# Rounding in the FP4 feed-forward of a three-layer block: the rounder made by ScalarE, its addition and subtraction moved from VectorE to GpSimd, and new orders of work

## What was changed

ScalarE makes the whole rounder in two passes: the square, and then a copy of it with the constant ROUND_BASE added, in place. The two passes that follow are plain additions and subtractions of two tensors. GpSimd makes them inside q_restore, and the sign of its block scale turns to positive; for three pieces (OWN: qx of pair 7, qh of tiles 13 and 15) VectorE makes them. The division of the weights' quotient on VectorE is put after the second pair's cross-attention normalisation. The order of steps of all four engines is new, with 27 filler matmuls instead of 25 at the start and 42 instead of 28 at the end.

```diff
@@ -65,6 +65,8 @@
 KEYS_DONE = (3, 5)
 LAST = PAIRS - 1
 
+OWN = ((7, 'qx'), (13, 'qh'), (15, 'qh'))
+
...
@@ -84,8 +86,8 @@
 l_kvT_psum l_kvT l_kv_psum l_kv l_oT_psum l_oT l_o_psum l_rz l_an l_anT_psum l_anT l_out_psum l_res l_done
 f7_norm f_stats f_mv f_pre f_pow f_norm f_xqT_psum f_xqT f_gate_psum f_up_psum f_tanh f_silu f_u f_h f_h_last f_hqT_psum f_hqT
 f_out_psum f_done f_stored
-qx_absmax qx_scale qx_nscale qx_rscale qx_y qx_square qx_t qx_q qx_done
-qh_absmax qh_scale qh_nscale qh_rscale qh_y qh_square qh_t qh_q qh_done
+qx_absmax qx_scale qx_nscale qx_rscale qx_y qx_square qx_rounder qx_t qx_q qx_own_t qx_own_q qx_done
+qh_absmax qh_scale qh_nscale qh_rscale qh_y qh_square qh_rounder qh_t qh_q qh_own_t qh_own_q qh_done
 """.split()
 
 
@@ -263,6 +265,12 @@
                 return fn[:, :], fy[:, 0:2 * D], fe[:, :], fsc[:, :, 0:XB]
             return fh[:, n % 2, :], hy[:, n % 2, 0:INNER], he[:, n % 2, :], hsc[:, n % 2]
 
+        def rounded(n, q):
+
+            if (n, q) in OWN:
+                return q + "_own", OWN.index((n, q)) + 1 - sum(k != q for _, k in OWN[:OWN.index((n, q))])
+            return q, sum((m, q) not in OWN for m in range(n + 1))
+
         def like(ap, other):
             if len(other.shape) == 2:
@@ -434,17 +442,28 @@
             def q_scale(n, q):
                 _, _, _, sc = quantised(n, q)
                 pool.wait_ge(sem[q + "_absmax"], n + 1)
-                pool.tensor_scalar(sc[:, 1, :], sc[:, 0, :], -SIXTH, -FLOOR if q == "qx" else -2 * FLOOR, ALU.mult,
-                                   ALU.min).then_inc(sem[q + "_scale"], 1)
+                pool.tensor_scalar(sc[:, 1, :], sc[:, 0, :], SIXTH, FLOOR if q == "qx" else 2 * FLOOR, ALU.mult,
+                                   ALU.max).then_inc(sem[q + "_scale"], 1)
 
             def q_back(n, q):
                 _, y, _, sc = quantised(n, q)
                 pool.wait_ge(sem[q + "_scale"], n + 1)
-                pool.wait_ge(sem[q + "_q"], n + 1)
+                done, count = rounded(n, q)
+                pool.wait_ge(sem[done + "_q"], count)
                 pool.tensor_tensor(blocks(y), blocks(y), over(sc[:, 1, :]), ALU.mult).then_inc(sem[q + "_done"], 1)
+
+            def q_add(n, q):
+                _, y, r, _ = quantised(n, q)
+                mine, count = rounded(n, q)
+                pool.wait_ge(sem[q + "_rounder"], n + 1)
+                pool.tensor_tensor(y, y, r, ALU.add).then_inc(sem[mine + "_t"], 1)
+                pool.wait_ge(sem[mine + "_t"], count)
+                pool.tensor_tensor(y, y, r, ALU.subtract).then_inc(sem[mine + "_q"], 1)
 
             def q_restore(n, q):
                 q_scale(n, q)
+                if (n, q) not in OWN:
+                    q_add(n, q)
                 q_back(n, q)
 
@@ -468,28 +487,27 @@
-            x_rstd(0); x_kblk(0); x_rstd(1); x_norm(1); x_kblk(1); x_rstd(2); x_res(0); x_norm(2); x_kblk(2)
-            x_res(1); x_rstd(3); x_kblk(3); x_norm(3); x_kblk(4); x_kblk(5); l_rstd(0); l_norm(0); w_round()
-            x_res(2); l_rstd(1); l_norm(1); x_kblk(6); x_rstd(4); w_back(); x_res(3); x_norm(4); x_kblk(7)
-            l_rstd(2); l_low(1); l_norm(2); x_kblk(8); x_rstd(5); l_low(2); x_norm(5); x_kblk(9); x_rstd(6)
...
-            q_restore(7, "qx"); f_h(13); q_restore(11, "qh"); q_divide(12, "qh"); q_divide(13, "qh")
-            q_restore(12, "qh"); q_restore(13, "qh"); q_divide(14, "qh"); q_divide(15, "qh")
-            q_restore(14, "qh"); q_restore(15, "qh")
+            x_rstd(0); x_kblk(0); x_kblk(1); x_rstd(1); x_norm(1); x_kblk(2); x_kblk(3); x_rstd(2); x_res(0)
+            x_norm(2); x_kblk(4); x_rstd(3); l_rstd(0); l_norm(0); x_norm(3); x_kblk(5); x_rstd(4); x_kblk(6)
+            x_res(1); x_kblk(7); x_norm(4); l_res(0); l_res(1); x_rstd(5); l_rstd(1); l_norm(1); w_round()
+            x_norm(5); x_rstd(6); x_res(2); w_back(); l_low(1); x_kblk(8); x_kblk(9); l_rstd(2); l_norm(2)
...
+            f_rstd(7); q_restore(11, "qh"); q_divide(7, "qx"); f_h(12); f_h(13); q_restore(7, "qx")
+            q_divide(12, "qh"); q_divide(13, "qh"); q_restore(12, "qh"); q_restore(13, "qh"); q_divide(14, "qh")
+            q_divide(15, "qh"); q_restore(14, "qh"); q_restore(15, "qh")
@@ -791,50 +809,51 @@
-            busy_first(8); x_v(0); x_k(0); busy_first(2); x_k(1); x_inT(0); busy_first(2); x_q(0); o_bias()
-            busy_first(1); x_inT(1); x_scores(0); busy_first(1); x_k(2); x_scores(1); x_probT(0); x_v(1); x_q(1)
...
-            l_feature(7, 6); f_xqT(5); l_feature(7, 7); l_kvT(15); l_feature(7, 8); f_gate(10); l_kv(15)
-            l_feature(7, 9); l_anT(6); f_up(10); l_out(6); l_oT(14); f_up(11); l_oT(15); f_hqT(7); busy_last(1)
-            l_o(7); f_gate(11); busy_last(3); l_anT(7); f_xqT(6); l_out(7); f_down(3); f_up(12); f_gate(12)
-            f_hqT(8); busy_last(2); f_hqT(9); f_up(13); f_gate(13); f_down(4); busy_last(2); f_hqT(10)
-            busy_last(3); f_xqT(7); busy_last(2); f_gate(14); f_up(14); f_hqT(11); f_gate(15); busy_last(8)
-            f_hqT(12); f_up(15); f_down(5); f_hqT(13); busy_last(5); f_down(6); f_hqT(14); busy_last(2)
-            f_hqT(15); f_down_last(14); f_down_last(15)
+            busy_first(8); x_k(0); x_v(0); busy_first(1); x_inT(0); x_k(1); x_q(0); busy_first(2); x_scores(0)
+            x_scores(1); busy_first(1); o_bias(); busy_first(1); x_inT(1); x_v(1); x_q(1); x_probT(0); x_k(2)
...
+            f_up(11); l_kvT(14); f_hqT(7); l_feature(7, 7); l_feature(7, 8); l_kv(14); f_gate(10)
+            l_feature(7, 9); l_kvT(15); f_gate(11); l_oT(14); f_down(3); l_kv(15); f_hqT(8); l_oT(15)
+            busy_last(3); l_o(7); f_xqT(6); l_anT(7); busy_last(2); l_out(7); f_hqT(9); f_gate(12); f_up(12)
+            f_down(4); f_gate(13); f_up(13); f_hqT(10); busy_last(4); f_hqT(11); busy_last(6); f_down(5)
+            f_xqT(7); busy_last(2); f_gate(14); f_gate(15); f_up(14); f_up(15); busy_last(5); f_hqT(12)
+            busy_last(5); f_hqT(13); busy_last(10); f_down(6); busy_last(2); f_hqT(14); busy_last(3); f_hqT(15)
+            f_down_last(14); f_down_last(15)
@@ -965,13 +984,14 @@
                 act.activation(fu[:, t % 2, :], up_bank(t)[:, 0:INNER], ACT.Copy).then_inc(sem["f_u"], 1)
 
             def q_square(n, q):
-                _, y, sq, _ = quantised(n, q)
+                _, y, r, _ = quantised(n, q)
                 act.wait_ge(sem[q + "_y"], n + 1)
-                if q == "qx":
-                    act.wait_ge(sem["qx_q"], n)
-                elif n > 1:
-                    act.wait_ge(sem["qh_q"], n - 1)
-                act.activation(sq, y, ACT.Square, scale=LIFT).then_inc(sem[q + "_square"], 1)
+                if n >= (1 if q == "qx" else 2):
+                    last, count = rounded(n - (1 if q == "qx" else 2), q)
+                    act.wait_ge(sem[last + "_q"], count)
+                act.activation(r, y, ACT.Square, scale=LIFT).then_inc(sem[q + "_square"], 1)
+                act.wait_ge(sem[q + "_square"], n + 1)
+                act.activation(r, r, ACT.Copy, bias=ROUND_BASE).then_inc(sem[q + "_rounder"], 1)
 
             def f_hqT(t):
@@ -1001,42 +1021,42 @@
-            x_v(0); x_k(0); x_inT(0); x_q(0); x_k(1); x_inT(1); x_exp(0); x_k(2); p_high(); x_q(1); x_exp(1)
-            x_pT(0); x_inT(2); x_pT(1); x_q(2); st_ones(); x_exp(2); x_onT(0); x_v(1); x_pT(2); x_exp(3); x_v(2)
...
-            l_kv(14); l_exp(7, 6); l_exp(7, 7); f_xqT(5); l_kvT(15); l_exp(7, 8); f_tanh(10); l_kv(15)
-            l_exp(7, 9); l_anT(6); f_u(10); q_square(8, "qh"); l_oT(14); f_u(11); l_oT(15); f_hqT(7)
-            q_square(6, "qx"); f_tanh(11); q_square(9, "qh"); l_anT(7); f_xqT(6); f_hqT(8); f_u(12)
-            q_square(10, "qh"); f_tanh(12); f_hqT(9); f_tanh(13); q_square(7, "qx"); q_square(11, "qh"); f_u(13)
-            f_hqT(10); f_xqT(7); f_tanh(14); q_square(12, "qh"); f_tanh(15); f_hqT(11); q_square(13, "qh")
+            x_k(0); x_v(0); x_inT(0); x_k(1); x_q(0); x_inT(1); x_exp(0); x_v(1); x_q(1); x_exp(1); x_k(2)
+            x_pT(0); x_pT(1); x_k(3); st_ones(); x_onT(0); p_high(); x_inT(2); x_exp(2); x_q(2); x_exp(3)
...
+            l_anT(6); q_square(8, "qh"); l_exp(7, 5); f_u(11); l_exp(7, 6); l_kvT(14); f_hqT(7); l_exp(7, 7)
+            l_exp(7, 8); f_tanh(10); l_kv(14); l_exp(7, 9); q_square(9, "qh"); l_kvT(15); f_tanh(11); l_oT(14)
+            l_kv(15); q_square(6, "qx"); l_oT(15); q_square(10, "qh"); f_hqT(8); l_anT(7); f_xqT(6); f_hqT(9)
+            q_square(11, "qh"); f_tanh(12); f_u(12); f_hqT(10); f_u(13); f_tanh(13); q_square(7, "qx")
+            f_hqT(11); f_xqT(7); q_square(12, "qh"); f_tanh(14); f_tanh(15); q_square(13, "qh")
@@ -1188,14 +1208,12 @@
                 dve.reciprocal(like(inverse, steps), steps).then_inc(sem[q + "_rscale"], 1)
 
             def q_round(n, q):
-
-                _, y, sq, _ = quantised(n, q)
-                dve.wait_ge(sem[q + "_square"], n + 1)
-                dve.scalar_tensor_tensor(out=y, in0=sq, scalar=ROUND_BASE, in1=y, op0=ALU.add,
```

(82 more changed lines are left out.)

152 lines of the change are left out of this document (54 added, 98 removed).

## The program it belongs to

```python
def fp4_quant_dequant(x):              # blocks of 16 along the last dim
    xb = x.reshape(shape[:-1] + (shape[-1] // BLOCK, BLOCK))
    scale = jnp.max(jnp.abs(xb), axis=-1, keepdims=True) / 6.0
    scale = jnp.maximum(scale, jnp.float32(1e-12))
    xn = xb / scale
    idx = jnp.searchsorted(_MID, jnp.abs(xn))
    q = _GRID[idx] * jnp.sign(xn) * scale      # grid 0, 0.5, 1, 1.5, 2, 3, 4, 6
    return q.reshape(shape)

def fp4_linear(x, w):
    return jnp.einsum('bsk,nk->bsn', fp4_quant_dequant(x), fp4_quant_dequant(w))

x = x + xattn(layernorm(x), ctx, ctx)          # 16 heads, causal softmax, Wo, bo
x = x + linear_attn(layernorm(x))              # elu(q @ proj) + 1, same for k
xn = layernorm(x)
h = silu(fp4_linear(xn, w_gate)) * fp4_linear(xn, w_up)
x = x + fp4_linear(h, w_down)
```

## The kernel as it stood

| | before |
|---|---|
| median of 3 runs | 260.06 us (257.39 to 260.25) |
| profiled execution | 259.48 us, span 257.5 us |
| TensorE matmul busy | 234.2 us (91%) |
| VectorE busy | 210.7 us (82%) |
| ScalarE busy | 193.5 us (75%) |
| GpSimd busy | 169.7 us (66%) |
| chain that ended last | TensorE 48%, VectorE 16%, issue 11%, ScalarE 9%, GpSimd 7% |

### Profiler output for the unedited kernel

The page is one execution under the profiler, slowest core; times in us unless marked ns, Lnnn a source line. Parts: engine busy times, 40 slices in busy tenths (PEclk is TensorE's granted clock), DMA queues, the critical chain, the costliest instruction groups (busy, mean ns, idle before and its releaser), DMA issues.

```text
span 257.5 us, 8516 instructions
## 1 busy us (share of the span) xinstructions
PE 234.2 (91%) x3193; PEld 171.2 (66%) x3200; DVE 210.7 (82%) x426; ACT 193.5 (75%) x340; POOL 169.7 (66%) x268
## 2 busy tenths in 40 slices
PE   7798779789999999999999999999998998887884
PEld 3355537566679879766888776777775786554363
DVE  5398944685989498698998988898999899799892
ACT  2388727689988979998997988978699979336421
POOL 5899991996492845667848892045765554878762
PEclk9999979999999999999999999999999999999999
DMA  7920004113140004110120113112003100000001
GB/s 219 404 94 3 1 4 93 33 43 71 43 94 4 3 3 95 31 43 3 43 46 3 42 35 84 33 36 49 23 3 89 37 20 3 4 18 23 0 23 41
DMA packets 8567, 12.48 MB, mean 48 GB/s; under 512 B 1872, under 2 KB 4816, under 8 KB 8400
## 3 DMA queue, kind: packets, MB, share of 16 engines
q1 hardware_dynamic: 8240, 11.62, 16.5%
q10 hardware_dynamic: 288, 0.33, 0.5%
HBM read 4.60 MB, written 1.05 MB: 22 GB/s over the span
## 4 chain that ended last, share of the span: by engine, by line
PE 48%; DVE 16%; issue 11%; ACT 9%; POOL 7%; SPq 4%; DMA 3%; POOLq 0%; DVEq 0%; ACTq 0%
PE XA L588 5%; PE LF L648 5%; PE LA L682 4%; PE LF L653 4%; PE LA L664 3%; PE XS L575 3%; SPq L291 3%; DVE hy L1194 3%; ACT ebuf L924 3%; DVE kp L1137 2%; PE XS L562 2%; PE FA L740 2%; DMA st<-low 2%; PE LA L672 2%; SPq L299 2%
## 5 line engine op out<-in xcount | busy, mean ns | idle before, releaser
L924 ACT ACTIVATE ebuf<-LF 128x1024 f32<-128x1024 f32 (+1 forms) x74 | 61.8, 841 | 7.8 <-PE LF L653 3.6
L1137 DVE SCALAR_TENSOR_TENSOR kp<-ebuf,LF 128x1024 f32<-128x1024 f32 (+1 forms) x38 | 36.9, 981 | 7.7 <-ACT ebuf L924 4.9
L1137 DVE SCALAR_TENSOR_TENSOR qp<-ebuf,LF 128x1024 f32<-128x1024 f32 (+1 forms) x36 | 34.9, 974 | 7.4 <-ACT ebuf L924 6.4
L391 POOL TENSOR_TENSOR kblk<-kT,con 128x512 f32<-128x512 f32 x31 | 32.4, 1066 | 3.5 <-ACT kT L862 3.5
L648 PE MATMUL LF<-pst,st 128*128 128x512 f32 x60 | 25.1, 483 | 1.2 <-DMA st<-low 0.5
L653 PE MATMUL LF<-st,pst 128*128 128x256 f32 x112 | 22.7, 315 | 1.8 <-DVE kp L1137 1.1
L444 POOL TENSOR_TENSOR hy<-hy,hsc 128x352 f32<-128x352 f32 x16 | 12.8, 800 | 14.4 <-DVE hy L1197 13.7
L423 POOL TENSOR_TENSOR fh<-fh,fu 128x352 f32<-128x352 f32 x14 | 13.3, 952 | 10.9 <-ACT fu L965 10.8
L653 PEld LDWEIGHTS LF<-st,pst 128*128 128x128 f32 x112 | 16.1, 189 | 5.7 <-issue 3.1
L432 POOL TENSOR_TENSOR hy<-fh,hsc 128x352 f32<-128x352 f32 x16 | 12.6, 788 | 9.5 <-DVE hsc L1188 8.1
L682 PE MATMUL LA<-qp,kv 128*32 128x128 f32 x512 | 17.3, 275 | 1.0 <-DVE xall L1156 0.8
(11 more groups left out here) (196 smaller groups left out, 635.1 us busy)
## 6 DMA issues: line engine op xcount, KB each, us to landing
st<-high SPq DMA_DIRECT2D x64, 64.0 KB, 2.0
st<-low SPq DMA_DIRECT2D x32, 64.0 KB, 2.0
kp<-in_stacked SPq DMA_DIRECT2D x1, 1024.0 KB, 9.3
out<-xall SPq DMA_DIRECT2D x7, 128.0 KB, 1.8
xall<-in_x SPq DMA_DIRECT2D x1, 768.0 KB, 5.9
cT<-in_ctxT SPq DMA_DIRECT2D x1, 768.0 KB, 7.3
wcat<-in_ffn SPq DMA_DIRECT2D x1, 576.0 KB, 10.2
ws<-in_w SPq DMA_DIRECT2D x1, 384.0 KB, 4.0
```

The lines of the kernel that those rows point to most:

```text
L391: pool.tensor_tensor(*own_keys(p, s, b), ALU.mult).then_inc(sem["x_kblk"], 1)
L924: act.activation(e, banks, ACT.Exp, scale=1.0 / E).then_inc(sem["l_e"], 1)
L1137: dve.scalar_tensor_tensor(out=dst[:, 512 * units[0]:512 * units[0] + 512 * len(units)], in0=e, scalar=E, in1=banks, op0=ALU.min, op1=ALU. ...
```

## Expected

TensorE was taken to bound the middle, the rounding chain of VectorE, ScalarE and GpSimd the end. Terms -2 (170 to 200 us), -2 (start), +1.2, +1.3 and -1 (end) sum to -2.5 us: 257.5 us, range 251 to 263.5.

## Timing with the edit

New time over old: 0.9952, so close to no change.

The kernel after took 257.17 us, median of 20 runs (256.67 to 259.65). The kernel before took 259.50 us beside it, also 20 runs (257.38 to 261.67). The ratio of the times, after to before, is 0.9952, with a 95% interval of 0.993 to 0.9973: a small gain that is clear of noise, some 1.2 us. The two medians alone would say 0.991, or 2.3 us. Before's 20 times stand in three groups, six at 257.38 to 257.84 us, eleven at 259.36 to 260.25 and three at about 261.6, so its median moves by almost 2 us with the share of each group; the ratio leaves the last three out as slow executions, and it is the surer figure. The profiled execution of after has a span of 255.3 us, that of before 257.5 us.

A forecast was written before the change was run, and what follows sets the result against it.

The forecast's parts named there:

- The later weights' division and the new starting order may give 2 us: At the start, where TensorE has gaps: dividing the weights later and the new starting order may give 2 us.
- From 170 to 200 us a less crowded VectorE may close most of TensorE's gap, 2 us: 170 to 200 us, TensorE busy 27.83 of 30: less VectorE work may close most of its gap, gaining 2 us.
- Work taken off VectorE in the middle buys nothing: Between 110 and 140 us: TensorE is busy all 30.00 us, VectorE 27.32, so taking work off VectorE gains nothing.
- The end costs 1.2 + 1.3 - 1 = 1.5 us: In the end: second ScalarE pass +1.2 us, extra GpSimd pieces +1.3, orders advanced by about one feed-forward piece -1.
- ScalarE's second pass: In each end piece's chain, qx 7 and qh 15: 0.49 us plus a hand-over, +1.2 us.
- GpSimd's crowding: From 220 us on: GpSimd, busy 25.8 of 38 us, gets about four more pieces at 1.9 us; +1.3 us sticks out.
- GpSimd's two passes per piece: Rounding on GpSimd: about 0.952 us a pass, 26.7 us plus 9.7 for qx; busy from 169.7 to some 206 us.
- the 26.3 us of the roundings taken off it: VectorE loses 14 of 16 qh roundings, 19.3 us, and seven of eight qx roundings, an estimated 7.0 us.
- The way to the other side: In the end: GpSimd becomes the bottleneck, late pieces wait, 6 us more, 264 us; slower by over 2%: 0.12.

## Review

### Why the prediction was right, and where its steps were not

The forecast was 257.5 us with a range of 251 to 263.5, and the kernel took 257.17. The direction and the small size were right; the hit to 0.3 us is in part luck. The sum was made of an expected gain of 2 us in the start, 2 us in the stretch from 170 to 200 us, and 1.5 us given back in the end, 2.5 us in all. It was taken off 260 us, where the median of three runs stood (260.06); the median of 20 is 259.50, and the gain is 2.3 us by the medians and 1.2 us by the ratio of the runs. For the three terms the runs show 2.7 us, nothing, and 1.3 us back. With one term too small and one too large the sum came out near.

**The main cause of the gain is the new place of the weights' division on VectorE.** In the old place its passes ran beside GpSimd's steps for the first normalisation of the linear attention, which took 1.23, 0.80 and 1.23 us instead of 0.22, 0.20 and 0.71, and TensorE stood still for 2.2 us and went on at its lower clock level. With the division put back alone the kernel after took 261.4 us, 4.2 us more by the medians and 3.5 us by the ratios. With the division's passes cut to 16 of 1152 columns the kernel before took 255.89 us and the kernel after 257.16: before gains 2.7 us (2.4 us among the runs at full clock), after nothing, and the gain of the change is gone. With these passes out of the way in both kernels, the rest of the change together costs 1.3 us (255.89 against 257.16).

**"The later weights' division and the new starting order may give 2 us."** No mechanism was given, and the term was too small: the division's place alone is worth 2.7 us. When 15% of TensorE's work was done the lead in the traces was 3.7 us (48.8 against 52.5 us), before's loss of clock included. The step missed that a pass of VectorE stretches GpSimd's, and that TensorE's clock goes down behind the gap: 16 score matmuls took 1.93 instead of 1.05 us there.

**"From 170 to 200 us a less crowded VectorE may close most of TensorE's gap, 2 us."** This step failed. VectorE fell from 28.27 to 23.02 us of 30 in that stretch, and TensorE went from 27.83 to 28.07. The lead was 3.8 us at 60% of TensorE's work and 2.5 at 80% (145.8 and 191.5 us in the new kernel): nothing was won there, and if anything some of it was lost.

**"Work taken off VectorE in the middle buys nothing."** As a forecast of this change it held: the lead was 4.2 us at 30% of TensorE's work and 3.8 us at 60%. As a rule about VectorE it did not. With two extra passes on VectorE for each piece that GpSimd rounds, for which nothing waited, the new kernel took 279.48 us, 22 us more, some part of which may be that these passes also hold GpSimd up. The load and the order belong together: the old orders with the rounding on GpSimd took 277.1 us, the new orders with all roundings on VectorE 275.22. The move neither paid by itself nor could the new orders do without it, as they were laid out.

**"The end costs 1.2 + 1.3 - 1 = 1.5 us."** Near in size: with the division's passes out of the way in both kernels the rest of the change costs 1.3 us, and in their traces the new one is 0.4 us behind at half of TensorE's work and 1.8 us at the end. ScalarE's second pass took 0.497 us (0.494 was assumed). The place was not right. Part of the loss comes before the end (0.6 us behind at 60% of the work, 1.9 at 80%). GpSimd's crowding lay not from 220 us on, where its busy time grew by 1.1 us and not by 7.6, but earlier, from 195 to 225 us. The windows of that stretch, first of before and then of after, have these columns: its bounds, its length, then busy us (and instructions) of PE, PEld, DVE, ACT, POOL, then the granted clock, the DMA share and GB/s.

```profile
195.00:225.00 30.00, 27.05 (x384) 20.35 (x386) 26.71 (x55) 23.48 (x43) 16.24 (x29) 1.00 0.11 27
```

```profile
195.00:225.00 30.00, 26.80 (x381) 19.50 (x380) 22.85 (x45) 26.36 (x51) 27.68 (x44) 1.00 0.07 17
```

GpSimd goes from 16.24 to 27.68 of 30 us. Its passes make up the chain from 198 to 225 us almost without a break. The last of it (start, duration, what):

```profile
224.79 0.63 POOL fy L453
...
225.47 0.44 PE FA L734 x2
...
226.03 0.41 PE LA L720 x2
...
228.16 0.43 DVE xall L1176
```

The transpose of the last attention rows (L720) stands behind the transpose of a quantised piece (L734) in TensorE's order, and that one waited 0.44 us for GpSimd. But the attention rows themselves were no earlier. They came from VectorE at 225.88 us, and L734 ended at 225.91:

```profile
225.46 0.42 DVE L1168 TENSOR_TENSOR lan<-LA,lrz 128x256 f32<-128x256 f32 x1
```

So at this place GpSimd costs 0.03 us at most, although the chain runs through it. After was 8.4 us ahead at the end of the linear attention for pair 6 (210.6 against 219.0 us) and 0.6 us ahead for pair 7 (228.2 against 228.8). The orders differ there, so this is not all loss; how many of the 1.3 us that the rest of the change costs come from GpSimd's crowding was not tried and stays open.

**GpSimd's two passes per piece** were priced at 0.952 us for 352 columns and took 0.856; its busy time became 198.3 us, not 206. VectorE's busy time fell by 18.7 us, to 192.0, and not by the 26.3 us of the roundings taken off it.

**The way to the other side** (every late piece waits for GpSimd, 264 us) did not come about: the whole rest of the change costs 1.3 us. With the old orders kept, the split was far on that side, 277.1 us.

### What to carry to other kernels

When two engines share a resource, a long pass that nobody waits for can be on the path: look for short steps of the other engine that take several times their usual duration, and move the pass to where that engine has no short steps that TensorE waits for. A large shift of load between engines and a small step moved to another place come in one change here, and the small one is the gain; cut the suspected pass to a few columns in both kernels before believing in the large one. In a fixed order an engine that is busy for 75% may still have no free room: when passes are added or removed, redo the order.

### What the runs showed of the hardware

VectorE and GpSimd block each other for whole passes. GpSimd's step on 128x2 elements took 1.23 us beside VectorE's 1.33 us product of two SBUF tensors, against 0.22 us beside a pass with a PSUM input, and 0.80 us beside a 0.76 us TENSOR_SCALAR, against 0.20. Beside VectorE's feature steps, one of whose inputs comes from PSUM, GpSimd's passes kept their duration (0.852 to 0.861 us for 128x352). It goes the other way too: VectorE's TENSOR_SCALAR on 128x72 elements took 0.20 us in before, at 21.41 us, and 1.00 us in after, at 19.30 us, beside GpSimd's 1.05 us passes. The Trainium skill, page "SBUF — State Buffer", section "Who interferes with whom", says that a VectorE instruction with two SBUF inputs contends with a GpSimd instruction that reads SBUF, and so does one in a two-port mode, which tensor_scalar can enter, and that "Issue order, not op shape, decides who blocks." The rows here agree, in both directions.

A gap of TensorE costs more than its own length. After 2.22 us of standing still the profiled execution of before went on at the lower level (1.2 of 2.4 GHz) for some 3 us; its granted clock averaged 0.93 from 24 to 50 us (the third figure from the end of the row below), that of after 1.00. After 4.07 us in the kernel with the division put back eight transposes took 1.76 instead of 1.04 us. It doesn't happen every time: after's trace has a gap of 1.64 us at 30 us and stays at full clock, and before had a mean clock of 1.000 in 15 of 39 runs and 0.993 in 20, with 1.8 us between the medians, from the same program.

```profile
24.00:50.00 26.00, 21.72 (x291) 14.73 (x293) 15.99 (x32) 14.96 (x26) 19.31 (x24) 0.93 0.14 32
```
